# One three-result reduction for the second bank of a head's score maxima, and a join per half of the heads

### What is the reference?

```python
scores = jnp.einsum('bhki,bhqi->bhkq', k, q) / math.sqrt(HS)
scores = jnp.where(mask, scores, jnp.float32(NEG_INF))      # mask: key <= query
prob = jax.nn.softmax(scores, axis=2)                       # over the keys
combined = jnp.einsum('bhkq,bhkl->bhql', prob, v)
```

### What does the change do?

The second bank of `mx` now holds three blocks of 128 keys: the second query tile against keys 0 to 127, the second tile against keys 128 to 255 (with the mask), and the first tile against keys 0 to 127 (with the mask). One instruction reduces the bank to three results per head, which go to the first three places of `nmax`; the maxima of the third tile go to a fourth. Since the scores are negated in the reduction, a minimum over the first two places joins the second tile's two blocks. It is taken once per half of the heads, at the head of `split_maxima`, and signals a semaphore for which the split waits. The three tiles now stand in another order in `nm_parts`, and the transposes pick them by `NM_PLACE`.

```diff
+NM_PLACE = [1, 0, 2]
...
-        nmax = sb("nmax", [128, NT, H])
+        nmax = sb("nmax", [128, NT + 1, H])
...
-                    pe.matmul(mx[:, 1, :].rearrange("p (a c) -> p a c", a=2)[:, :, 0:128], ident_bf[:], mask_bf[:], start=True, stop=False, skip_group_check=True)
-                    pe.matmul(mx[:, 1, 0:128], q[0:SROWS, h, 0:128], k[0:SROWS, h, 0:128], start=False, stop=False, skip_group_check=True)
-                    pe.matmul(mx[:, 1, 128:384], q[0:SROWS, h, 128:256], k[0:SROWS, h, 0:256], start=False, stop=True,
+                    pe.matmul(mx[:, 1, 128:384], ident_bf[:], mask_bf[:], start=True, stop=False, skip_group_check=True)
+                    pe.matmul(mx[:, 1, 256:384], q[0:SROWS, h, 0:128], k[0:SROWS, h, 0:128], start=False, stop=False, skip_group_check=True)
+                    pe.matmul(mx[:, 1, 0:256], q[0:SROWS, h, 128:256], k[0:SROWS, h, 0:256], start=False, stop=True,
                               skip_group_check=True).then_inc(mxb_ready, 1)
...
-                                          nm_parts[:, t, :, :].rearrange("p a h -> p (a h)"), ident_bf[:])
+                                          nm_parts[:, NM_PLACE[t], :, :].rearrange("p a h -> p (a h)"), ident_bf[:])
...
-                    nc.vector.tensor_reduce(nmax[:, 2, h:h + 1], mx[:, 0, 0:T], AX.X, ALU.max, negate=True).then_inc(mxa_done, 1)
+                    nc.vector.tensor_reduce(nmax[:, NT, h:h + 1], mx[:, 0, 0:T], AX.X, ALU.max, negate=True).then_inc(mxa_done, 1)
                     dve.wait_ge(mxb_ready, H * m + h + 1)
-                    nc.vector.tensor_reduce(nmax[:, 0, h:h + 1], mx[:, 1, 0:128], AX.X, ALU.max, negate=True)
-                    nc.vector.tensor_reduce(nmax[:, 1, h:h + 1], mx[:, 1, 128:384], AX.X, ALU.max, negate=True).then_inc(mxb_done, 1)
+                    nc.vector.tensor_reduce(nmax[:, 0:NT, h], mx[:, 1, 0:384].rearrange("p (a c) -> p a c", c=128), AX.X, ALU.max,
+                                            negate=True).then_inc(mxb_done, 1)
...
-                    src = nmax[:, :, half * HH:(half + 1) * HH]
+                    src = nmax[:, 1:NT + 1, half * HH:(half + 1) * HH]
                     dve.wait_ge(mxa_done, H * m + (half + 1) * HH)
                     dve.wait_ge(mxb_done, H * m + (half + 1) * HH)
+                    nc.vector.tensor_tensor(src[:, 0], nmax[:, 0, half * HH:(half + 1) * HH], src[:, 0], ALU.min).then_inc(tile_max_ready, 1)
                     wait(dve, nmt_ready, 2 * m + half)
+                    dve.wait_ge(tile_max_ready, 2 * m + half + 1)
                     nc.vector.tensor_copy(nm_parts[:, :, 0, :], src).then_inc(nm_chain, 1)
```

### What did one profiled run look like?

One profiled execution on the slowest core, in us unless ns is written; L12 is line 12 of the kernel. 1 busy time (PEld: TensorE's weight loads), 2 busy tenths in 40 slices (PEclk: granted clock), 3 DMA queues, 4 the chain that ended last, 5 costly groups with the idle time before them and its releaser, 6 DMA issues.

```text
span 829.9 us, 16635 instructions
## 1 busy us (share of the span) xinstructions
PE 616.3 (74%) x4011; PEld 440.4 (53%) x4012; DVE 522.4 (63%) x1830; ACT 276.3 (33%) x596; POOL 406.5 (49%) x643
## 2 busy tenths in 40 slices
PE   3837599999878879789877687999899998950000
PEld 3524365656546556465544265877777777740000
DVE  2418476786867748678673145477777777756443
ACT  0201245463544525445444333333333333310000
POOL 3303154546939548386564755125555555543221
PEclk9769899999999989999987579799999999985555
DMA  4072745529175581763915553834444454416562
GB/s 141 27 119 30 121 56 87 91 55 169 54 135 116 97 146 53 119 129 86 152 59 195 222 165 123 220 103 151 149 135 150 133 153 148 130 53 207 189 199 101
DMA packets 87267, 103.07 MB, mean 124 GB/s; under 512 B 13987, under 2 KB 77374, under 8 KB 86832
## 3 DMA queue, kind: packets, MB, share of 16 engines
q1 hardware_dynamic: 73840, 75.89, 39.7%
q0 software_dynamic: 11840, 24.98, 9.3%
q10 hardware_dynamic: 1536, 1.61, 1.0%
HBM read 59.30 MB, written 44.73 MB: 125 GB/s over the span
## 4 chain that ended last, share of the span: by engine, by line
PE 47%; DMA 16%; DVE 10%; issue 10%; POOL 8%; SPq 5%; ACT 3%; DVEq 0%; POOLq 0%; ACTq 0%
PE ex L710 14%; DMA yc<-results 7%; PE pv L722 7%; PE work L558 4%; PE work L703 4%; DMA Ks<-qk_scratch 4%; PE pv L542 3%; DMA qk_scratch<-qkp 3%; SPq L334 3%; PE work L579 3%; POOL expert_rows L1301 2%; PE mx L717 2%; ACT P L778 2%; DVE nmax L999 1%; POOL P L1312 1%
## 5 line engine op out<-in xcount | busy, mean ns | idle before, releaser
L1390 POOL DMA_INDIRECT results<-scaled,place_i x108 | 106.2, 984 | 112.2 <-issue 58.6
L710 PE MATMUL ex<-w,rowsT 128*128 (+1 forms) x528 | 139.3, 387 | 0.3 <-ACT rowsT L876 0.3
L778 ACT ACTIVATE P<-ex 128x742 f32<-128x742 f32 x120 | 94.6, 789 | 72.7 <-PE ex L530 69.3
L1301 POOL DMA_INDIRECT expert_rows<-n,row_i x96 | 101.4, 1056 | 32.5 <-issue 21.9
L710 PEld LDWEIGHTS ex<-w,rowsT 128*128 128x128 f32 x528 | 91.4, 193 | 9.7 <-issue 1.0
L999 DVE TENSOR_REDUCE nmax<-mx 128x1 f32<-128x371 f32 x128 | 68.6, 536 | 36.7 <-PE mx L502 32.4
L1312 POOL TENSOR_SCALAR_AFFINE_SELECT P<-P 128x256 f32<-128x256 f32 x128 | 52.5, 410 | 67.0 <-ACT P L778 65.7
L876 ACT ACTIVATE rowsT<-work 128x256 f32<-128x256 f32 x132 | 50.4, 383 | 94.0 <-PE work L703 85.3
L722 PE MATMUL pv<-w,hiddenT 128*128 (+1 forms) x264 | 79.9, 385 | 0.0
L1168 DVE COPY hiddenT<-mx 128x128 f32<-128x128 f32 x132 | 38.3, 291 | 58.2 <-PE mx L717 58.2
L558 PE MATMUL work<-convw,xT 128*128 128x256 f32 (+1 forms) x240 | 63.5, 418 | 7.3 <-DVE u L1007 7.3
(11 more groups left out here) (190 smaller groups left out, 1301.5 us busy)
## 6 DMA issues: line engine op xcount, KB each, us to landing
rows<-expert_rows SPq DMA_DIRECT2D x132, 134.5 KB, 2.1
qk_scratch<-qkp SPq DMA_DIRECT2D x16, 556.5 KB, 5.2
Qs<-qk_scratch SPq DMA_DIRECT2D x96, 92.8 KB, 3.6
Ks<-qk_scratch SPq DMA_DIRECT2D x96, 92.8 KB, 5.4
yc<-results SPq DMA_DIRECT2D x16, 512.0 KB, 6.2
w<-w_in SPq DMA_DIRECT2D x3, 2176.0 KB, 14.7
yc<-results SPq DMA_DIRECT2D x8, 460.0 KB
expert_rows<-n SPq DMA_DIRECT2D x24, 134.5 KB
```

Source lines behind the costliest of these rows:

```text
L710: mm = pe.matmul(ex[:, u % 2, 0:2 * HID], rowsT[:, u % 2, 128 * c:128 * (c + 1)], w13[:, c, bass.ds(e, 1), :].rearrange("p a h -> p (a h)" ...
L778: nc.scalar.activation(P[:, h % 8, :, :], scores_bank(h, M)[:, :, 0:T], ACT.Exp).then_inc(exp_done, 1)
L1301: nc.gpsimd.indirect_dma_start(out=expert_rows, out_offset=bass.IndirectOffsetOnAxis(ap=row_i[0:ROWS[t], n:n + 1], axis=0), in_=n2[0:ROWS[ ...
L1390: nc.gpsimd.indirect_dma_start(out=results, out_offset=bass.IndirectOffsetOnAxis(ap=place_i[:, u:u + 1], axis=0), in_=scaled[:, u, :], in_ ...
```

### What were the times without the change?

| What | Value |
|---|---|
| median of 3 runs | 828.33 us (821.75 to 832.0) |
| span of the profiled execution | 829.9 us |
| TensorE matmuls busy | 616.3 us (74%) |
| TensorE weight loads busy | 440.4 us (53%) |
| VectorE busy | 522.4 us (63%) |
| GpSimd busy | 406.5 us (49%) |
| ScalarE busy | 276.3 us (33%) |
| reductions L999, L1001, L1002 (128 of each) | 68.6, 36.2 and 52.8 us busy |

### What was expected?

TensorE was taken as the fuller engine, with VectorE setting the pace in places. Reductions saving 8 us less joins costing 7 us left perhaps 1 us of the total: 827 us, likely within 820 to 833 us.

### What happened to the run time?

Change in run time: +0.82%.

The kernel became slower: 835.65 us median of 14 runs against 828.95 us for the kernel before, ratio 1.0082 with a 95% interval of 1.0051 to 1.0112. All ratios here are of the fast executions alone, so they need not equal the quotient of the medians beside them. The forecast was 827 us, a touch faster.

The account below looks back on a forecast made before the run.

Parts of the forecast that it names:

- That TensorE, and VectorE in places, set the pace: From about 55 to 431 us: TensorE fuller, busy 35.29 of 40 us against VectorE's 30.84, which paces in places.
- the wait for VectorE that it did list: Weight load of a head's first score matmul waits for the previous head's first reduction: 36.6 us in 48 waits.
- That the three-result reduction saves about 0.06 us a head: Per head on VectorE: one reduction of 0.47 us replaces a pair holding 0.53 us, 8 us of VectorE time in all.
- That 16 joins cost about as much as the reductions save: Ahead of the split: 16 joins over 128x8 elements at 0.45 us cost 7 us, against 8 us saved.
- The 50 ns that the sum gave a semaphore: Each join's semaphore ahead of the split: some 50 ns, within the 0.45 us set down per join.
- The sum: VectorE's net saving near 1 us; only the part inside waits on the reductions reaches the end, perhaps 1 us.
- The way to the other side: Each batch's second join, at step's end, takes the long form, paid in full: 8 x 0.8 = 6 us, about 834.

### Why was the prediction wrong?

The main cause of the measured outcome is a side effect of one declaration. The extra column of `nmax` moved the stacked queries and keys by 64 bytes in SBUF, and the loads that write them, 742 bytes to a row, then took longer: the median time to landing of the key loads rose from 5.4 to 6.3 us, and the mean time of a packet of that size from 70.9 to 78.8 ns. 64 unused bytes in front of those stacks, with nothing else changed, made the old kernel slower by 0.77% (interval 0.42 to 1.12%); the change itself cost 0.82% (0.51 to 1.12%). The whole change with the stacks at their old addresses measured 0.12% above the kernel before (-0.19 to 0.43%), so no difference can be told.

- **That TensorE, and VectorE in places, set the pace:** right inside a step, but not complete. Each step's first score matmul also waits for the loads of the keys. TensorE's idle time ended by them was 20.8 us before and 25.9 us after, and the forecast did not list this wait, although it stood in the same view as the wait for VectorE that it did list.
- **That the three-result reduction saves about 0.06 us a head:** right. It held VectorE for 0.46 us, the two reductions that it replaces for 0.53 us, from start to start.
- **That 16 joins cost about as much as the reductions save:** about right, with the joins set a little too dear. They lasted 7.6 us in sum, but in the split behind them (the maxima cut into bf16 parts) the subtraction got shorter, so the whole split with its join took 28.0 us over the kernel where the split alone had taken 23.6. That is 4.4 us against some 9 us (128 heads at 0.07 us, an estimate from one head), and VectorE's busy time fell by 2.9 us. The 50 ns that the sum gave a semaphore stood in no row; in the traces the first copy starts 34 to 104 ns behind the join's end. That the net worth was close to nothing is shown by a kernel with the whole change and every other tensor at its old address, 831.52 us against 831.4.
- **The sum, "perhaps 1 us of the total" and 827 us:** this is the step that failed. It counted instructions and took all else as unchanged, so the transfers' time stood in it at nothing, without a reason. It left out that one more column in a tensor moves every tensor declared behind it. The price of that was some 0.8%, about 7 us, and the time came out above the range.
- **The way to the other side, a long join at each step's end for about 834 us:** near the measured 835.65 us by number and wrong by cause. The second join of a batch did take the long form, 0.78 to 0.79 us in seven of the eight batches. But it was not paid in full: there the split with its join took 2.29 us where the split alone had taken 2.08, as the subtraction fell from 0.82 to 0.18 us. With the join left out and the addresses as changed, the kernel was still 0.52% slower (0.16 to 0.87%); with the join in and the old addresses there was no loss to be told.

How the delay grows on its way is seen in the traces of the kernels before and after, and no run tested it by itself. In one step the matmul unit idled 1.54 us for the keys instead of 0.73, and then a part of the next ten microseconds ran at the lower clock level (granted 0.83 instead of 1.00), and the three heads there took 1.15 us longer. That the place of the stacks, and with it the loads, is at the root is shown by the runs. How the loss divides between idle time and clock stays open: over all the score maxima the granted clock was 0.96 before and 0.95 after, but also 0.95 with the stacks at a multiple of 256 bytes, the fastest kernel of all.

### What carries over to other kernels?

When a diff changes the size of an on-chip tensor, look at what is declared behind it: a change's time can be that of the moved addresses and not of its instructions. To tell the two apart, run the old kernel with the same bytes of unused space, and the new one with the old layout; both are edits of one or two lines. And where many short rows are written by DMA on a path that something waits for, try their start at a multiple of 256 bytes: here, with 224 unused bytes in front of the stacks, the old kernel took 827.35 us instead of 835.97.

### What did the hardware show that was not expected?

Rows of 742 bytes with a pitch of 768 bytes were written by the same number of packets in all kernels, and only their start differed. They make up two thirds of the queue's packets of that size. With rows that began 0, 32 and 96 bytes behind a multiple of 256, such a packet took 62.5, 70.9 to 73.1 and 78.6 to 79.4 ns in the mean, and the queue took 37.7, 39.7 to 40.6 and 41.4 to 42.2% of the DMA engines' time. The median landing of the key loads was 4.5, 5.4 to 5.6 and 6.0 to 6.6 us. The kernel's time went with it: 1.1% below, level, and 0.5 to 0.8% above.

The Trainium skill (DMA: Bandwidth & Descriptors, section How a descriptor splits into AXI transactions) states that a descriptor which does not start at a multiple of 256 bytes begins with a transaction from the boundary below it, and that the bytes ahead of its start are fetched but unused and still cost beats of 32 bytes. The Trainium skill words this for what is read; taken over to the written rows, as an estimate by this rule, 742 bytes from 0, 32 and 96 need 3, 4 and 4 transactions and 24, 25 and 27 beats. In transactions alone the last two would be equal, and this case's traces show that they are not; in beats the three stand in the measured order. The sizes do not fit: the beats grow by 4 and 13%, the mean packet time by some 13 and 26%. Whether the writes are split in this way no run here shows, so what makes 96 bytes worse than 32 is left open.

Instructions of VectorE over a few elements in SBUF were also far from constant: the same subtraction over 24 elements took 182 to 826 ns before, and 182 to 406 ns in the changed kernel. The timeline of one step's end, GpSimd and then VectorE's split, first before (the GpSimd row holds two instructions back to back):

```profile
136.31 1.69 POOL L1340 TENSOR_TENSOR qkp<-r,qkp 128x371 bf16<-128x371 f32 x2 [1.07 <-ACT qkp L802]
...
136.39 0.80 DVE L1044 CAST nm_parts<-nmax 128x24 bf16<-128x24 f32 x1
137.22 0.82 DVE L1046 TENSOR_TENSOR nm_res<-nmax,nm_parts 128x24 f32<-128x24 f32 x1
138.08 0.18 DVE L1048 CAST nm_parts<-nm_res 128x24 bf16<-128x24 f32 x1
```

then after:

```profile
135.94 1.69 POOL L1346 TENSOR_TENSOR qkp<-r,qkp 128x371 bf16<-128x371 f32 x2 [1.07 <-ACT qkp L806]
...
136.01 0.79 DVE L1047 TENSOR_TENSOR nmax<-nmax 128x8 f32<-128x8 f32 x1
136.90 0.75 DVE L1050 CAST nm_parts<-nmax 128x24 bf16<-128x24 f32 x1
137.69 0.18 DVE L1052 TENSOR_TENSOR nm_res<-nmax,nm_parts 128x24 f32<-128x24 f32 x1
```

In seven of the eight batches the first two instructions of the second half's split are the long ones, whichever they are. Each starts while one of the two GpSimd instructions runs and ends some 20 to 40 ns behind that one's end. The third comes behind them and is short: 0.18 us, be it a copy or the subtraction. So the join took a long place from the subtraction, which fits its small price. That VectorE waits for GpSimd there is a reading of the traces; no run tried it.
